# Reordering the prologue of the two 16-wide attentions in a four-layer cross-attention and feed-forward kernel

### What is the reference?

```
q = xn @ Wq (+ bq);  k = ctx @ Wk (+ bk);  v = ctx @ Wv (+ bv)      # L3x: no biases, and v = k
attn = softmax(q k^T / sqrt(16))                                   # per head, 256 x 256
x = x + (attn v) @ Wo (+ bo)
```

### What does the change do?

`ones_into` on GpSimd sets the ones of all four stacks and, in L0x, the zero row; VectorE no longer does. SP issues the bias rows and ctx1 before part 1 of x, and parts 2 and 3 of x after the stacks of batches 0 and 1; the stack of batch 2 waits for the rows of batch 0. `measure` of parts 1, 2 and 3 moves to (r, t) = (-3, 5), (-1, 1) and (1, 2), from t=7 of rounds -4, -3 and -2. In rounds before 0, `low_k` stands before the maxima of its step, `low_max` of batch 0 too, and `send_rows` of batch 0 at t=5 instead of 6. GpSimd waits for the small transfers only at round 0, t=6; TensorE waits for `setup` only at its first `times_v`.

```diff
--- before.py
+++ after.py
@@ -2386,6 +2386,7 @@
         return 8 * g + 2 * (i % E4) + i // E4
 
     FILLS = {0: ("q",), 1: ("xnT",), 2: ("k",), 4: ("out", "mT"), 6: ("v",)}
+    MEASURE = {(-3, 5): 1, (-1, 1): 2, (1, 2): 3}
     AHEAD = {"q": 3, "xnT": 4, "k": 3, "out": -1, "mT": 1, "v": 1}
 
     def fills_of(r, t):
@@ -2473,7 +2474,7 @@
         params = Norm(core, ctx, tag)
         measured = sem("measured")
         x_in = [sem(f"x_in{g}") for g in range(len(groups))]
-        ident_in, ident_ready = sem("ident_in"), sem("ident_ready")
+        ident_in, ident_ready, zeros_ready = sem("ident_in"), sem("ident_ready"), sem("zeros_ready")
         x_view = dram["x"].rearrange("b (j p) d -> p (b j) d", p=P)
 
         block = ctx.enter_context(nc.Block())
@@ -2516,6 +2517,8 @@
                     sp.wait_ge(t_ready, H * (b - STACKS + 1))
                 else:
                     sp.wait_ge(ones_rows, b + 1)
+                if b == 2:
+                    sp.wait_ge(rows_in[0], 32)
                 sp.wait_ge(q_saved, 16 * (b + 1))
                 load(q_stack[b % STACKS], q_dram[b % 2], Q_TERMS, b)
                 sp.wait_ge(k_saved, 16 * (b + 1))
@@ -2536,13 +2539,13 @@
                 column(bk_col, b_k)
             load_ctx(0)
             load_weights(wk, w_k, wk_in)
-            for g in range(1, len(groups)):
-                load_x(g)
             if b_v:
                 sp.dma_start(bv_row[:, :], dram[b_v].partition_broadcast(P)).then_inc(small_in, 16)
             if b_o:
                 sp.dma_start(bo_row[:, :], dram[b_o].partition_broadcast(P)).then_inc(small_in, 16)
             load_ctx(1)
+            if first:
+                load_x(1)
             if w_v:
                 load_weights(wv, w_v, wv_in)
             load_weights(wo, w_o, wo_in)
@@ -2550,6 +2553,8 @@
                 restack(b)
                 if b + 2 < B:
                     load_ctx(b + 2)
+                if b + 2 < len(groups):
+                    load_x(b + 2)
 
         @block.gpsimd
         def _(pool):
@@ -2587,12 +2592,24 @@
                 nc.gpsimd.tensor_tensor(halves[n % (RING // 2)][:, :, :], p[:, :, 0, :], p[:, :, 1, :], ALU.add)\
                   .then_inc(halved, 1)
 
-            if N_SMALL:
-                pool.wait_ge(small_in, N_SMALL)
+            def ones_into(b):
+                if b:
+                    pool.wait_ge(q_split, b)
+                nc.gpsimd.memset(k_stack[b][96:P, :, :], 1.0).then_inc(ones_rows, 1)
+                pool.wait_ge(ones_rows, b + 1)
+
+            if first:
+                nc.gpsimd.memset(core.zeros[:, :], 0.0).then_inc(zeros_ready, 1)
+                pool.wait_ge(zeros_ready, 1)
+            ones_into(0)
             for r in range(-3, B):
                 for t in range(HALVES):
                     if r >= 0:
                         halve(r, t)
+                    if t == 5 and r + 4 < STACKS:
+                        ones_into(r + 4)
+                    if N_SMALL and r == 0 and t == 6:
+                        pool.wait_ge(small_in, N_SMALL)
                     if r + 3 < B:
                         if t == 2:
                             rest_q(r + 3)
@@ -2700,8 +2717,8 @@
                 act.wait_ge(small_in, N_SMALL)
             for r in range(-4, B + 1):
                 for t in range(HALVES):
-                    if t == 7 and 0 < r + 5 < len(groups):
-                        measure(r + 5)
+                    if (r, t) in MEASURE and MEASURE[r, t] < len(groups):
+                        measure(MEASURE[r, t])
                     if 0 <= r < B:
                         exp(r, 2 * t)
                         exp(r, 2 * t + 1)
@@ -2717,7 +2734,7 @@
                         mid_k(r + 3)
                     if t == 4 and 0 <= r + 1 < B:
                         take_mT(r + 1)
-                    if t == 6 and 0 <= r + 1 < B:
+                    if t == (6 if r >= 0 else 5) and 0 <= r + 1 < B:
                         send_rows(r + 1)
                     if t == 6 and 0 <= r < B:
                         inverse(r, 0)
@@ -2738,11 +2755,8 @@
                 nc.vector.scalar_tensor_tensor(shift[:, ts], core.mean[:, ts], -1.0, core.rstd[:, ts], ALU.mult, ALU.mult)\
                   .then_inc(shift_ready, 1)
 
-            if first:
-                nc.vector.memset(core.zeros[:, :], 0.0)
-            else:
+            if not first:
                 measure(0)
-            nc.vector.memset(k_stack[0][96:P, :, :], 1.0).then_inc(ones_rows, 1)
             for i in range(2):
                 nc.vector.memset(v[i][:, :, :, :], 0.0)
             for i in range(2):
@@ -2839,23 +2853,25 @@
 
             for r in range(-4, B + 1):
                 for t in range(HALVES):
-                    if t == 7 and 0 < r + 5 < len(groups):
-                        measure(r + 5)
+                    if (r, t) in MEASURE and MEASURE[r, t] < len(groups):
+                        measure(MEASURE[r, t])
                     if t == 4 and 0 <= r + 3 < B:
                         rest_k(r + 3)
+                    if t == 4 and r < 0 <= r + 3:
+                        low_k(r + 3)
+                    if t == 5 and r == -1:
+                        low_max(r + 1)
                     for b, i in scores_at(r, t):
                         maximum(b, i)
-                    if t == 4 and 0 <= r + 3 < B:
+                    if t == 4 and 0 <= r and r + 3 < B:
                         low_k(r + 3)
-                    if t == 0 and 0 < r + 4 < STACKS:
-                        nc.vector.memset(k_stack[r + 4][96:P, :, :], 1.0).then_inc(ones_rows, 1)
                     if t == 0 and 0 <= r < B:
                         take_v(r)
                     if t == 1 and 0 <= r - 2 < B:
                         statistics(r - 2)
                     if t == 3 and 0 <= r - 1 < B:
                         divide(r - 1, 1)
-                    if t == 5 and 0 <= r + 1 < B:
+                    if t == 5 and 0 <= r and r + 1 < B:
                         low_max(r + 1)
                     if t == 5 and 0 <= r - 1 < B:
                         residual(r - 1)
@@ -2953,6 +2969,8 @@
                 if u == 0 and n >= 2:
                     pe.wait_ge(o_ready, n - 1)
                 if quad == 0:
+                    if b == 0:
+                        pe.wait_ge(setup, 1)
                     bank, m = place["v", b]
                     pe.wait_ge(free[bank], m + 1)
                 for kt in range(TB):
@@ -2969,7 +2987,6 @@
                                            skip_group_check=True)
                 ins.then_inc(pv_done, 1)
 
-            pe.wait_ge(setup, 1)
             if first:
                 pe.wait_ge(ident_ready, 1)
             for r in range(-4, B + 1):
```

### What did one profiled run look like?

One profiled execution on the slowest core, in us unless ns is written; L12 is line 12 of the kernel. 1 busy time (PEld: TensorE's weight loads), 2 busy tenths in 40 slices (PEclk: granted clock), 3 DMA queues, 4 the chain that ended last, 5 costly groups with the idle time before them and its releaser, 6 DMA issues. The chain is left out here.

```text
span 3050.3 us, 51183 instructions
## 1 busy us (share of the span) xinstructions
PE 2582.2 (85%) x19346; PEld 1823.1 (60%) x19362; DVE 1750.5 (57%) x3932; ACT 1330.9 (44%) x2672; POOL 914.2 (30%) x755
## 2 busy tenths in 40 slices
PE   4999949789679999999999846379898429999998
PEld 2677625567564555555555435256664428888887
DVE  6677758738555666665656459768785412222222
ACT  2667568716642434343434358446564101111111
POOL 1677620003100221122221202246564442222222
PEclk8999979999799999999999979789999559999999
DMA  6667510110010000000000000266672412333332
GB/s 161 138 134 145 109 42 1 32 32 2 6 46 26 5 8 5 8 5 8 5 8 2 1 32 1 57 135 134 126 138 41 172 65 54 88 68 67 72 70 31
DMA packets 154901, 173.87 MB, mean 57 GB/s; under 512 B 24352, under 2 KB 134208, under 8 KB 154688
## 3 DMA queue, kind: packets, MB, share of 16 engines
q1 hardware_dynamic: 129408, 136.72, 20.2%
q0 software_dynamic: 14496, 20.36, 3.7%
q10 hardware_dynamic: 10784, 13.90, 1.4%
HBM read 120.70 MB, written 49.71 MB: 56 GB/s over the span
## 5 line engine op out<-in xcount | busy, mean ns | idle before, releaser
L239 POOL TENSOR_TENSOR L2x_halves_sum<-L2x_probs 128x512 f32<-128x512 f32 x128 | 162.9, 1273 | 799.1 <-ACT L2x_probs L254 799.1
L1344 PE MATMUL L3f_pH<-L3f_xgT,L3f_W 128*128 128x256 f32 x1184 | 264.8, 381 | 9.0 <-ACT L3f_hT L1373 8.2
L1352 PE MATMUL L3f_pY<-L3f_W,L3f_hT 128*128 128x256 f32 x1184 | 261.7, 379 | 0.0
L338 DVE TENSOR_REDUCE L2x_mx<-L2x_pS 128x2 f32<-128x512 f32 x256 | 165.1, 688 | 163.0 <-PE L2x_pS L468 162.9
L1344 PEld LDWEIGHTS L3f_pH<-L3f_xgT,L3f_W 128*128 128x128 f32 x1184 | 225.5, 191 | 42.4 <-ACT L3f_hT L1373 10.6
L1373 ACT ACTIVATE L3f_hT<-L3f_pH,L3f_b 128x256 f32<-128x256 f32 x148 | 69.6, 474 | 410.6 <-PE L3f_pH L1344 347.2
L1352 PEld LDWEIGHTS L3f_pY<-L3f_W,L3f_hT 128*128 128x128 f32 x1184 | 222.1, 190 | 28.7
L2805 DVE TENSOR_REDUCE L3x_mx<-L3x_pS 128x2 f32<-128x512 f32 x256 | 164.9, 686 | 82.7 <-PE L3x_pS L2929 80.4
L2805 DVE TENSOR_REDUCE L0x_mx<-L0x_pS 128x2 f32<-128x512 f32 x256 | 164.7, 686 | 79.6 <-PE L0x_pS L2929 77.7
L2587 POOL TENSOR_TENSOR L3x_halves<-L3x_probs 128x512 f32<-128x512 f32 x128 | 162.8, 1274 | 133.6 <-ACT L3x_probs L2631 132.7
L2587 POOL TENSOR_TENSOR L0x_halves<-L0x_probs 128x512 f32<-128x512 f32 x128 | 162.9, 1274 | 107.9 <-ACT L0x_probs L2631 105.5
(11 more groups left out here) (559 smaller groups left out, 5949.5 us busy)
## 6 DMA issues: line engine op xcount, KB each, us to landing
L0x_k_stack<-L0x_k_parts_dram SPq DMA_DIRECT2D x112, 128.0 KB, 7.3
L3x_k_stack<-L3x_k_parts_dram SPq DMA_DIRECT2D x112, 128.0 KB, 7.4
L0x_q_stack<-L0x_q_parts_dram SPq DMA_DIRECT2D x32, 384.0 KB, 5.7
L3x_q_stack<-L3x_q_parts_dram SPq DMA_DIRECT2D x32, 384.0 KB, 5.6
L3f_W<-in_L3f_W ACTq DMA_DIRECT2D x12, 1024.0 KB
L3f_xg<-tokens_by_expert SPq DMA_DIRECT2D x38, 260.0 KB
L0x_q_parts_dram<-L0x_q_parts SPq DMA_DIRECT2D x16, 384.0 KB, 2.8
L0x_k_parts_dram<-L0x_k_parts SPq DMA_DIRECT2D x16, 384.0 KB, 3.8
```

The source lines that it names most:

```text
L239: nc.gpsimd.tensor_tensor(halves_sum[n % 2][:, :, :], probs[n % 2][:, :, 0, :], probs[n % 2][:, :, 1, :], ALU.add).then_inc(halved, 1)
L338: nc.vector.tensor_reduce(mx[:, :, 2 * p + u], pS[u][:, :].rearrange("p (j s) -> p j s", j=TB), AX.X, ALU.max).then_inc(max_done, 1)
L1344: ins = nc.tensor.matmul(pH[c % 4][:, 0:TILE], W1[par][:, kc, c * P:(c + 1) * P], xgT[:, kc, :], start=kc == 0, stop=kc == KC - 1)
L1352: ins = nc.tensor.matmul(pY[j][:, 0:D], hT[:, c, j * P:(j + 1) * P], W2[par][:, c, :], start=c == 0, stop=c == HCH - 1)
```

### How long did it take before?

| | |
|---|---|
| median of three timed runs | 3062.08 us (3059.81 to 3066.41) |
| profiled execution | 3052.62 us, span 3050.3 us |
| TensorE matmul / weight load busy | 2582.2 (85%) / 1823.1 us (60%) |
| VectorE / ScalarE / GpSimd busy | 1750.5 (57%) / 1330.9 (44%) / 914.2 us (30%) |
| first transposed score of L0x | at 84.25 us |
| first instructions of L3x, its first transposed score | at 1946, 2014.98 us |

### What happened to the run time?

Faster: a run takes 1.1% less time than it did.

The kernel after takes 3027.15 us (median of 6 runs, 3020.84 to 3038.41), the kernel before in the same session 3062.93 (6 runs, 3053.49 to 3072.20). The ratio is 0.9889, interval 0.9862 to 0.9916: 26 to 42 us faster. A second session measured the same kernel at 0.9934 (0.9907 to 0.9961), 12 to 28 us faster. The profiled execution took 3020.84 us (3052.62 before).

A forecast was written before the change was run, and what follows sets the result against it. TensorE bounds the full rounds; the prologues are bound by waits for small transfers, VectorE's memsets and measures, and row transfers. L0x -11.5 and L3x -11.3 make -22.8 us, from 3062.08 to 3039 us (range 3028 to 3055).

The forecast's parts named there:

- (1): L0x: xnT(0) ready 10.0 us earlier, memsets off VectorE, bias rows sooner; L3x: transposes no longer wait for `ones`, -5.75 us.
- (2): L0x: measure(1) moved behind low_k(0), first score at 39.0 us; L3x: first score to rest_k(2) shorter, -2.5 us.
- (3): L0x: first score to rest_k(2) (T0) takes 18.0, -5.5 us; L3x: rows land sooner, first transposed score (R0) -6.0 us.
- (4): L0x: stack(1) lands later than wanted, +0.8 us; L3x: stack(2), loaded after the rows, comes late, +2.1 us.
- (5): L0x: rows land earlier with no stack(2) in flight, first transposed score -2.8 us; L3x: low_k beside GpSimd, +0.35 us.
- (7): L0x, full round 1: measure(3), now placed there, has nothing idle to hide it, +4.3 us (+2 to +6.4).
- (8): Prologues: GpSimd's new memset taken as 9.3 us (bounds 3.47 and 9.3); cost 0 (0 to +2 over both attentions).
- (9): Both attentions: low_k(0) slowed because it now runs beside GpSimd's ones_into(1), +0.35 us in each.
- A: Prologues: the rows are not late because of stack(2), so their gain is lost; -14 us, 3048 us; chance 0.13.
- B: Full rounds absorb the lateness: measure(3) costs TensorE 1 us, stack(2) nothing; -29.5 us, 3032.5 us; chance 0.12.
- C: Prologues: stack loads become the bound and give the gain back; -4 us, 3058 us; chance 0.08.
- D: Full rounds: stack(2)'s 2.1 us lateness recurs in each of 14 rounds of both attentions, 59 us, about 3095 us; chance 0.05.

### Why was the prediction right, and where not?

In sum: sign and mechanisms held, the size came out 9 to 12 us short of the first session's result and within the second's. Nothing shows that surplus to be a step of the change. Between the two profiled executions it is 8.8 us (31.6 against 22.8), and 7.2 of them are L3x's rest, which moved -4.7 us where the forecast had +2.45; that is what the crossed batch of the profile before is worth (7.3 us on average over 12 executions). That the forecast missed such rounds is its real gap: it read the full rounds from one window without such a round (150 to 320) and took the crossing of rows and stack loads for a thing of batch 0 only.

L0x, by the steps of the prediction:
- (1) xnT(0) at 10.98; 10.9 was forecast. Right. (2) First score at 37.17 where 39.0 was forecast: measure(1)'s new place gave more than I took, 4.4 us between the kernel with old measures and the one after. I had put it in the bounds only, as 1 us.
- (3) First score to T0 18.7 us, 18.0 forecast; T0 at 55.87 (57.0). (4) Stack 1 cost nothing (0.8): TensorE idles 0.66 us before its first use at 55.51, for VectorE's maxima and not for a load, and just as long there before the change.
- (5) R0 8.9 us after T0 (8.8), at 64.74. The reason given was half right: no stack load was in flight, but not because of the hold, as the kernel without it showed.
- (6) Stack 2: 1.05 (1.3), 0.08 in the second execution. (7) measure(3) in round 1: the round takes 24.1 to 26.7 us in the five executions that have it there and 20.9 to 22.5 in the four of the old order, +3.9 on average (4.3). Right in size; the idle time at measure(3) itself is 2.94 of it, and a lower clock behind it in four of the five (a mean of 0.87 to 0.94 over the round), which the step did not have, is part of the rest.
- (8) GpSimd's memset takes 3.51 us, the lower bound, where I took 9.3 as the row of its own engine; the nearest operation was the better guide than the nearest engine. In L0x it cost nothing, as said. (9) low_k beside the memset takes 0.69 us, and in full rounds up to 1.34 and 1.35, no more than before: the term is 0, not +0.35. The section of the Trainium skill named there was right, and its sum 0.7 lower the better one.

L3x:
- (1) failed in size: the transposes start 6.7 us after L3x's first instruction instead of 9.7, -3.0 where -5.75 was forecast. The other 2.8 us were VectorE's blocked pair. With the memset put behind them the transposes come after 3.9 us, -5.7: the wait for `ones` was worth what the step said.
- (2) First score to T0 15.2 us (18.9 before), -3.7 where I took -2.5; the wait before stack 1 is 0.93, of which 0.66 was there before (0.5). (3) R0 7.0 us after T0 (7.5): right, and the hold is why. (4) Stack 2: 2.48 (2.1). Right. (5) low_k beside the memset takes 0.69 us here too, and 1.34 in most full rounds as before: 0, not +0.35. Together R0 is 55.9 after L3x's first instruction. The prediction's list of signs says 53, but its own terms make 69.0 - 13.75 = 55.2: that figure was a slip. Against the terms, the lock cost 2.8 us and (2) and (3) gave most of it back.

Rivals: A is refuted in L3x. B (rounds absorb all) would have given L0x's rest unchanged; it is 5.5 us longer on average, and round 1 shows why. C: TensorE waits for stacks 1 and 2 by 2.5 us at most, not 4 each. D: the hold at stack 2 left no mark on the later rounds (its threshold of 25.5 should read 26.2, 22.8 and the 3.4 of stack 2; nothing rests on it), but the kernel with a hold in every batch is D's mechanism made real: stacks have hardly any margin, and being issued 1.3 us or more late in every batch cost 38 us. Not run alone were the memsets leaving VectorE in L0x, low_k and low_max ahead of the maxima, and the rows sent one step earlier: what they gave is read from the timeline only.

Open: what decides in which batch the two issues cross in full rounds, since the executions of one kernel differ; what moves the untouched middle by up to 7 us; and how much of the difference between the two sessions (0.9889 and 0.9934) either explains, since each session has one profiled execution per kernel only.

### What carries over to other kernels?

When two engines issue transfers that one consumer waits for, read both issue times in every round, not only the median landing: here a small urgent transfer issued behind the first large load landed after 5 to 9 us instead of about 3, and a race of half a microsecond decided it. Fix the order by one queue (no cost seen here) rather than by a wait for the landing (38 us here). When work moves to GpSimd, look at what VectorE does in those microseconds on its critical chain, small operations too. And work that leaves a prologue for a saturated round is paid there: moving the measures gave 7.2 us in the prologue and lost as much behind it.

### What did the runs show of the hardware?

- A GpSimd memset of 32x4096 bf16 took 3.51 us, VectorE's of the same tile 3.47.
- That memset held a VectorE tensor_scalar, and the operation behind it, of 0.18 us each for 3.01 and 2.92 us; VectorE's low_k (two SBUF inputs) beside it took its normal 0.69.
- An 8 KB transfer on a queue of its own landed after 1.8 to 5.9 us (2.7 in the median, up to 3.4 in 93%) when its pair was issued 1.1 us or more ahead of a stack's ten loads, and after 5.1 to 8.8 us when issued level with the first of them or up to 1.1 us behind it.
- After 5.3 us in which TensorE idled, its granted clock was 0.59 over the next 5 us, though it was busy throughout. The two rounds around it were some 8 us too long, more than the idle time itself.
